# An attention block: row maxima in units of 320 and 448 keys, and another order of work where one batch hands over to the next

**Trace summary.** One profiled execution on the slowest core, in us unless ns is written; L12 is line 12 of the kernel. 1 busy time (PEld: TensorE's weight loads), 2 busy tenths in 40 slices (PEclk: granted clock), 3 DMA queues, 4 the chain that ended last, 5 costly groups with the idle time before them and its releaser, 6 DMA issues.

```text
span 4076.0 us, 84658 instructions
## 1 busy us (share of the span) xinstructions
PE 3933.8 (97%) x31730; PEld 2472.5 (61%) x31730; DVE 2217.9 (54%) x2809; ACT 2308.0 (57%) x3159; POOL 3004.5 (74%) x1639
## 2 busy tenths in 40 slices
PE   6999999999899999999989999999999999999997
PEld 3566665656656566565665656566567565656656
DVE  4555555565455555566545555556644555555552
ACT  2555555565455555556535555555654555555563
POOL 0778878777288888877728888887773888888893
PEclk9999999999999999999999999999999999999999
DMA  2000000120400000012130000002113000000004
GB/s 74 16 20 24 18 22 21 43 87 18 148 19 18 22 22 20 20 57 73 39 131 18 22 21 16 24 20 75 59 43 121 21 16 21 22 18 19 19 19 144
DMA packets 133751, 165.87 MB, mean 41 GB/s; under 512 B 61648, under 2 KB 110800, under 8 KB 132816
## 3 DMA queue, kind: packets, MB, share of 16 engines
q1 hardware_dynamic: 133328, 160.26, 12.5%
HBM read 122.17 MB, written 38.04 MB: 39 GB/s over the span
## 4 chain that ended last, share of the span: by engine, by line
PE 88%; issue 4%; DVE 3%; POOL 3%; DMA 2%; SPq 0%; ACT 0%; POOLq 0%; DVEq 0%; ACTq 0%
PE oacc L577 26%; PE scores L557 20%; PE pool_bank L495 13%; PE aux_banks L517 13%; PE pool_bank L507 7%; PE scores L656 3%; PE scores L553 3%; POOL denom L1087 3%; PE pool_bank L534 2%; DMA att_in<-att 1%; DVE maxima L864 1%; DVE turned L945 1%; DMA out<-probs 1%; PE scores L495 1%; PE scores L507 0%
## 5 line engine op out<-in xcount | busy, mean ns | idle before, releaser
L1087 POOL TENSOR_TENSOR denom<-denom,probs 128x768 f32<-128x768 f32 x1536 | 2829.3, 1842 | 568.3 <-ACT probs L756 473.3
L864 DVE TENSOR_REDUCE maxima<-aux_banks 128x2 f32<-128x768 f32 x1728 | 1657.2, 959 | 1389.1 <-PE aux_banks L517 1379.4
L756 ACT ACTIVATE probs<-scores 128x768 f32<-128x768 f32 x1728 | 1347.2, 812 | 1259.2 <-PE scores L557 1253.2
L577 PE MATMUL oacc<-probs,vals 128*64 128x384 f32 x6912 | 1277.0, 491 | 0.0
L517 PE MATMUL aux_banks<-k_hi,q_hi 64*128 64x384 f32 x3456 | 762.5, 437 | 43.2 <-DVE maxima L864 39.2
L577 PEld LDWEIGHTS oacc<-probs,vals 128*64 128x64 f32 x6912 | 471.1, 137 | 503.9 <-issue 466.8
L517 PEld LDWEIGHTS aux_banks<-k_hi,q_hi 64*128 64x128 f32 x3456 | 323.2, 184 | 693.2 <-issue 451.2
L769 ACT ACTIVATE scores<-seeds 128x768 f32<-128x768 f32 x864 | 700.1, 810 | 4.3 <-DMA out<-probs 4.3
L557 PE MATMUL scores<-q_hi,k_hi 64*128 64x384 f32 x3456 | 587.3, 335 | 22.7 <-ACT scores L769 22.6
L557 PE MATMUL scores<-q_lo,k_hi 64*128 64x384 f32 x3456 | 588.6, 335 | 0.0
L557 PE MATMUL scores<-q_hi,k_lo 64*128 64x384 f32 x3456 | 585.6, 334 | 0.0
(11 more groups left out here) (91 smaller groups left out, 1681.3 us busy)
## 6 DMA issues: line engine op xcount, KB each, us to landing
seeds<-neg_rows SPq DMA_DIRECT2D x96, 384.0 KB, 3.5
xtile<-x SPq DMA_DIRECT2D x72, 384.0 KB, 3.2
att<-o_norm SPq DMA_DIRECT2D x96, 192.0 KB, 1.9
att_in<-att SPq DMA_DIRECT2D x24, 768.0 KB, 6.3
probs<-x SPq DMA_DIRECT2D x24, 768.0 KB, 4.7
out<-probs SPq DMA_DIRECT2D x24, 768.0 KB, 5.2
neg_rows<-neg_cols SPq DMA_DIRECT2D x384, 0.8 KB
xn<-x SPq DMA_DIRECT2D x4, 1152.0 KB, 8.6
```

The costliest lines, as they stand in the source:

```text
L577: ins = mm(oacc[head(e), 0:N], vals[p % 2][:, kt, head(e)], prob(s)[:, e * N:(e + 1) * N], start=(kt == 0), stop=(kt == KT - 1))
L756: a(prob(s).rearrange("p (h n) -> p h n", n=N), scores[:, s % 2, :, 0:N], ACT.Exp, scale=SCALE).then_inc(probs_ready, 1)
L864: v.tensor_reduce(maxima[:, :, qt, kc], aux_banks[:, :, 0:N], AX.X, ALU.max).then_inc(aux_done, 1)
L1087: gp.tensor_tensor(acc, acc, prob(s), ALU.add).then_inc(added, 1)
```

**Timings so far.**

| | before |
|---|---|
| median of three runs | 4076.78 us (4074.82 to 4077.01) |
| the profiled execution's own time | 4077.72 us |
| its span in the profile | 4076.0 us |
| TensorE busy (matmul) | 3933.8 us, 97% |
| GpSimd busy | 3004.5 us, 74% |
| ScalarE busy | 2308.0 us, 57% |
| VectorE busy | 2217.9 us, 54% |
| unit reductions, L864 | 1728, 959 ns each |
| adds of the probabilities, L1087 | 1536, 1842 ns each |
| store of an output chunk, issue to landing | 5.2 us |
| load of an attention chunk, issue to landing | 6.3 us |

**Reference program.**

```python
xn = group_norm(x) * gn_w + gn_b                    # (4, 512, 2304), 32 groups
q, k, v = split(qkv_w @ xn + qkv_b)                 # 8 heads of 64 channels
weight = softmax((q * scale).T @ (k * scale))       # 2304 x 2304 for each head
a = weight @ v
return xn + proj_w @ a + proj_b
```

**Modification.** Three things are changed together. A unit of even number covers 320 keys and one of odd number 448. The attention chunks are read into raw buffers, the high and low parts have buffers of their own, and the split of the first chunk is made in quarters in the last slots of the stream; the sums of the last block are multiplied after the first chunk's projection; the seed of the next batch is written before the last chunk's outputs are saved, and the exponentials wait for the outputs and, four steps in, for the stores. VectorE's reading of the last block's sums (`take_recip`, with the transposes that turn them over) moves from the end of the stream into the projection.

```diff
+    UNIT_KEYS = (320, 448)
+    SPLIT_AT = 43
...
+        def unit_keys(kc):
+            start = kc // 2 * sum(UNIT_KEYS) + kc % 2 * UNIT_KEYS[0]
+            return slice(start, start + UNIT_KEYS[kc % 2])
...
+        proj_sb = probs[:, 0:2 * CT * N].rearrange("p (o n) -> p o n", n=N)
+
         def xres(i):
-            return probs[:, CT * N * i:CT * N * (i + 1)].rearrange("p (o n) -> p o n", n=N)
+            return probs[:, CT * N * (2 + i):CT * N * (3 + i)].rearrange("p (o n) -> p o n", n=N)
...
+        att_raw = [four(xtile[:, :, :].rearrange("p a b -> p (a b)")), att_raw1[:, :, :]]
+        att_hi = [att_hi0[:, :, :], four(k_hi[last_keys])]
+        att_lo = [att_lo0[:, :, :], four(k_lo[last_keys])]
...
+                        if blk == BLOCKS - 4:
+                            sp.wait_ge(xn_ready, XITEMS * (b + 1 if last else b + 2))
+                            sp.wait_ge(att_out, PRIMED + 16 * (BLOCKS * b + blk + 1))
+                            load_att(b, 0)
+                            load_att(b, 1)
+                        elif blk == BLOCKS - 2:
+                            sp.wait_ge(att_out, PRIMED + 16 * (BLOCKS * b + blk + 1))
+                            load_next_att(b, 0)
...
+            def load_next_att(b, tc):
+
+                sp.wait_ge(att_lo_ready, CT * (CH * b + tc + 1))
+                load_att(b, tc + 2)
...
             def projection(b):
-                sp.wait_ge(att_out, PRIMED + 16 * (BLOCKS * b + BLOCKS - 1))
-                load_att(b, 0)
-                load_att(b, 1)
-                put_block(b, BLOCKS - 1)
-
+                sp.wait_ge(pv_done, PRIMED + BSTEPS * (b + 1))
+                sp.wait_ge(added, PRIMED + ADDS * BLOCKS * (b + 1))
                 for tc in range(2):
-                    if tc == 1:
-                        sp.wait_ge(att_out, PRIMED + 16 * BLOCKS * (b + 1))
                     sp.dma_start(xres(tc), chan(x, b, tc)).then_inc(xres_in[tc], 16)
                 for tc in range(CH):
                     i = tc % 2
-                    if tc + 2 < CH:
-                        sp.wait_ge(proj_full, PJ * b + CT * (tc + 1))
-                        load_att(b, tc + 2)
+                    if tc == 2:
+                        sp.wait_ge(att_out, PRIMED + 16 * BLOCKS * (b + 1))
+                    if tc + 3 < CH:
+                        load_next_att(b, tc + 1)
+                    if tc == 0:
+                        put_block(b, BLOCKS - 1)
...
                 for e in range(2):
-                    last = mm(aux_banks[:, e, 0:N], q_hi[head(e), qt * 128:(qt + 1) * 128],
-                              k_hi[p % 2][head(e), chunk(kc)], start=True, stop=True)
+                    last = mm(aux_banks[:, e, 0:UNIT_KEYS[kc % 2]], q_hi[head(e), qt * 128:(qt + 1) * 128],
+                              k_hi[p % 2][head(e), unit_keys(kc)], start=True, stop=True)
...
-                finish(b, BLOCKS - 1, use(b, last, TAIL))
-                if not last:
-                    wait_free(pe, use(b, last, ("v", PAIRS, VG - 1)))
-
-            def projection(b):
+
+            def projection(b, last):
 
                 pe.wait_ge(wproj_lo_ready, 1)
                 for tc in range(CH):
                     i = tc % 2
+                    if tc == 1:
+                        finish(b, BLOCKS - 1, use(b, last, TAIL))
+                        if not last:
+                            wait_free(pe, use(b, last, ("v", PAIRS, VG - 1)))
...
             def exponentials(s, b):
 
+                if s == 0:
+                    act.wait_ge(out_ready, PRIMED + PJ * b)
+                if s == RING // 2:
+                    for i in range(2):
+                        act.wait_ge(stored[i], PRIMED + 16 * (CH // 2) * b)
...
-                seed(0, b)
...
-                att_high(b, 0)
+                    n = i - (PAIRS - 1) * SLOTS - SPLIT_AT
+                    if 0 <= n < CT:
+                        att_high(b, 0, slice(n, n + 1))
                 save_o(b, BLOCKS - 1)
...
+                    else:
+                        act.wait_ge(added, PRIMED + ADDS * BLOCKS * (b + 1) - (RING - 1 - n // 2))
                     a(proj_sb[:, n % 8, :], scores[:, n // 2 % 2, n % 2, 0:N], ACT.Identity,
                       bias=res_b[:, n % CT:n % CT + 1]).then_inc(proj_saved, 1)
                     if n % CT == CT - 1 and n // CT + 2 < CH:
                         att_high(b, n // CT + 2)
+                    if n == PJ - 3 and not last:
+                        seed(0, b + 1, PRIMED + PJ * b + n + 1)
...
             def batch(b, last):
-                for i in range(2):
-                    act.wait_ge(stored[i], PRIMED + 16 * (CH // 2) * b)
+                a(warm[:, :], ones[:, 0:1], ACT.Exp)
                 stream(b, last)
-                projection(b)
-
+                projection(b, last)
...
-                v.tensor_reduce(maxima[:, :, qt, kc], aux_banks[:, :, 0:N], AX.X, ALU.max).then_inc(aux_done, 1)
+                v.tensor_reduce(maxima[:, :, qt, kc], aux_banks[:, :, 0:UNIT_KEYS[kc % 2]], AX.X, ALU.max)\
+                    .then_inc(aux_done, 1)
...
-                att_low(b, 0)
+                    n = i - (PAIRS - 1) * SLOTS - SPLIT_AT - 1
+                    if 0 <= n < CT:
+                        att_low(b, 0, slice(n, n + 1))
+
+            def projection(b, last):
+                att_low(b, 1)
                 for piece in range(PIECES):
                     take_recip(b, BLOCKS - 1, use(b, last, TAIL), piece)
-
-            def projection(b):
-                att_low(b, 1)
```

More of the change, by code:

```diff
@@ L191, in attention_block_program @@
         wproj_lo = sb("wproj_lo", [128, CT, C], fp32r)
-        att_in = [sb(f"att_in{i}", [128, CT, N], fp32r) for i in range(2)]
+        att_hi0 = sb("att_hi0", [128, CT, N], fp32r)
+        att_lo0 = sb("att_lo0", [128, CT, N], fp32r)
+        att_raw1 = sb("att_raw1", [128, CT, N])
         groups = sb("groups", [128, 128])
@@ L200, in attention_block_program @@
         spare = sb("spare", [128, 1])
+        warm = sb("warm", [128, 1])
         small = sb("small", [128, 64])
@@ L223, in prob, with four @@
             return probs[:, s % RING * 2 * N:(s % RING + 1) * 2 * N]
+        proj_sb = probs[:, 0:2 * CT * N].rearrange("p (o n) -> p o n", n=N)
         def xres(i):
-            return probs[:, CT * N * i:CT * N * (i + 1)].rearrange("p (o n) -> p o n", n=N)
-        proj_sb = probs[:, 2 * CT * N:4 * CT * N].rearrange("p (o n) -> p o n", n=N)
-        att_hi = [buf[:, 0:CT * N].rearrange("p (k n) -> p k n", n=N)
-                  for buf in (k_hi[(PAIRS - 1) % 2], k_lo[(PAIRS - 1) % 2])]
+            return probs[:, CT * N * (2 + i):CT * N * (3 + i)].rearrange("p (o n) -> p o n", n=N)
+        def four(buf):
+            return buf[:, 0:CT * N].rearrange("p (k n) -> p k n", n=N)
+        last_keys = (PAIRS - 1) % 2
+        att_raw = [four(xtile[:, :, :].rearrange("p a b -> p (a b)")), att_raw1[:, :, :]]
+        att_hi = [att_hi0[:, :, :], four(k_hi[last_keys])]
+        att_lo = [att_lo0[:, :, :], four(k_lo[last_keys])]
         wproj_full = xtile[:, :, :].rearrange("p a b -> p (a b)")[:, 0:CT * C].rearrange("p (k n) -> p k n", n=C)
@@ L396, in stream @@
                     if s in PUT_AT:
-                        put_block(b, PUT_AT[s])
+                        blk = PUT_AT[s]
+                        put_block(b, blk)
+                        if blk == BLOCKS - 4:
[6 more added lines that the diff above has]
+                            load_next_att(b, 0)
                     if s % GS < GS - 1:
@@ L412, in load_att @@
                 i = tc % 2
-                sp.dma_start(att_in[i][:, :, :].bitcast(fp32), att[:, :, chunk(tc)]
-                             .rearrange("k c t -> c k t")).then_inc(att_back[i], 16)
+                sp.dma_start(att_raw[i], att[:, :, chunk(tc)].rearrange("k c t -> c k t")).then_inc(att_back[i], 16)
+            def load_next_att(b, tc):
+                sp.wait_ge(att_lo_ready, CT * (CH * b + tc + 1))
+                load_att(b, tc + 2)
             def chan(ap, b, tc):
@@ L645, in projection @@
                     i = tc % 2
+                    if tc == 1:
+                        finish(b, BLOCKS - 1, use(b, last, TAIL))
+                        if not last:
+                            wait_free(pe, use(b, last, ("v", PAIRS, VG - 1)))
                     for low in range(2):
-                        pe.wait_ge(att_lo_ready if low else att_hi_ready, CH * b + tc + 1)
-                        products = ([(wproj_hi, att_in[i])] if low
+                        pe.wait_ge(att_lo_ready if low else att_hi_ready, CT * (CH * b + tc + 1))
+                        products = ([(wproj_hi, att_lo[i])] if low
                                     else [(wproj_hi, att_hi[i]), (wproj_lo, att_hi[i])])
@@ L655, in projection @@
                                 for k in range(CT):
-                                    last = mm(scores[:, n // 2 % 2, n % 2, 0:N], w[:, k, ot * 128:(ot + 1) * 128],
```

(33 more changed lines are left out.)

**Effect.** Change in run time: -3.3%.

The changed kernel took 3941.05 us (median of four runs, 3939.92 to 3941.51) beside 4076.9 us for the kernel before on the same chip: a ratio of 0.9666, with a 95% interval of 0.9649 to 0.9682, or 136 us less. The forecast was 3972 us, with 3942 to 4012 us as its range.

A forecast was written before the change was run, and what follows sets the result against it. The prediction took TensorE, busy 97% of the span, as the bound. Seams of 59 us (48 at three seams, 11 in the last batch) and 45 us in the stream made 104 us off 4076.8: 3972 us, between 3942 and 4012.

The forecast's parts named there:

- The mechanism in the slot: Inner stream: the second unit's weight load began 0.16 us late; 320 keys end the reduction 0.15 us earlier, saving 0.10 us.
- allowed for 780: Inner stream: at most some 780 of 864 slots were expected to gain 0.10 us each.
- the discount from 78 to 45 us: Inner stream: 78 us counted as 45, for reductions delayed by VectorE's other work and slots set by GpSimd.
- my bound of 0.10 us in every slot that could gain: Inner stream: 0.10 us a slot in at most some 780 of 864 slots, 78 us.
- the seed (7.4 us): Between batches: the first scores wait 7.4 us for ScalarE's seed, which stood behind the last store.
- GpSimd (4.4): Between batches: the sums of the last block wait 4.4 us for GpSimd's adds.
- inside the projection (2.8): Inside the projection at a seam: 2.8 us go to late halves of the attention output.
- clock and a lone unit: Between batches: about 1.5 us for the low clock and the single unit around the seed's wait.
- 11 us for the last batch: Last batch: the first chunk hides at most 9 of GpSimd's 12.1 us, and 2.8 us inside the projection go: 11 us.
- The way to a slower kernel: Inner stream: the 448-key reduction outlasts the values' products, 0.15 us in 864 slots, seams give nothing: 4200 us; slower 0.02.

**Why the prediction missed its range by one microsecond: the stream was counted too low.**

**The main cause.** The kernel is 136 us faster (3941.05 beside 4076.9 us) for two separate reasons. 77 us come from the streams, the work within the four batches: VectorE's reduction of a slot's first unit of scores for the maxima ends earlier, so TensorE loads the second unit's weights behind the score products and not after them. 59 us come from the seams, the three hand-overs between batches and the end of the last one: TensorE stands idle less there, and runs more of them at the higher clock. With the new seam and equal units the kernel took 0.9854 of the time before; with VectorE reducing only 320 of 384 keys in even units, nothing else changed and TensorE's products as before, it took 0.9793.

**The mechanism in the slot: right, and right in size for one slot.** I read that the unit's two products take 0.44 us where hidden ones take 0.34, so 0.10 us a slot. In the trace after, a slot without projection weights lasts 3.21 us instead of 3.31, and the pieces of the units in one slot, in the chain of waits, go from 0.37 and 0.28 us to 0.34 and 0.20. Before, the second unit's load began together with its product in 856 of 864 slots; after, it began more than 0.12 us ahead of it in 797, where I had allowed for 780.

**The step that failed: the discount from 78 to 45 us.** I took off 33 us because other work of VectorE would delay some reductions, and because GpSimd, with 1.84 us an add, would set slots without projection weights anyway. Neither took anything off. The units' products lost 78.1 us (762.5 to 684.4 us), which was my bound of 0.10 us in every slot that could gain, and the streams 77.1. VectorE's other work stood mostly behind a slot's reductions and not ahead of them: in the kernel before only 26 of 864 first reductions began more than 0.3 us after the unit's products had ended. GpSimd is slower than TensorE in slots without projection weights (two adds of 1.84 us, where such a slot took 3.31), but the probabilities lie in a ring of eight, and TensorE goes on while GpSimd falls behind: those slots became 0.10 us shorter too. What GpSimd has not caught up by the end of a batch is paid there, and it is little. With the unequal units alone, in the old order of work, the streams became 81.2 us shorter by their own marks and the seams only 3.1 us longer; TensorE's waits for GpSimd's adds grew from 32.4 to 41.3 us in all. So I treated as a limit on every slot what is a limit on the batch. In the full change even this debt is mostly hidden, as the first projection chunk now runs ahead of the last block's sums. With those sums put back in front of it, TensorE waited 6.3 us for them at each of the three seams and 12.3 at the end, and the kernel was 34 us slower.

**The seams: the sum right, in part by luck.** I added the waits for the seed (7.4 us), for GpSimd (4.4) and inside the projection (2.8), with 1.5 for clock and a lone unit, to 16 us a seam, and 11 us for the last batch, 59 in all. Measured were 16.2, 15.8, 16.2 and 11.2 us, 59.4 in all. The terms did not come out one by one. At the first seam TensorE's idle time fell by 12.9 us (15.5 to 2.6) and not by 14.6, as a wait of 2.6 us remained ahead of the next batch's first unit. The other 3.3 us came from the granted clock, 0.91 before and 1.00 after, and not 1.5. In the last batch I took off 2.8 us of waits inside the projection, but in the kernel before the only wait of TensorE there is that of 12.1 us for GpSimd. It went down to 2.9 us, as I had counted, and the missing part came from the clock (0.89 to 0.97), where I had counted nothing.

**The way to a slower kernel did not occur.** I had feared that the reduction of 448 keys would outlast the products with the values. It takes 1.09 us, and in a slot without projection weights it ends 0.24 us before the next unit's weights are loaded (978.79 and 979.03 us). With units of 288 and 480 keys, where it takes 1.16 us, the kernel took 0.9681 of the time before, still no worse than measurement allows.

**The two durations that the slot rests on.** The loads of the score products run 0.17 us ahead of them in this case's trace, and the unit's load 0.14 us once its reduction is done. The Trainium skill, "TensorE: Matmul & The Clock Gate", section "Step-by-step: what each phase is for", says that TensorE may bring a weight load ahead of running products when row groups don't conflict or the load goes to the background weights; the trace agrees that loads run ahead. A reduction of 768 elements takes 959 ns. The Trainium skill, "VectorE: DVE Perf Modes", section "The TRN2 errata", puts an operation of VectorE from PSUM at 120 cycles and one per element at 0.96 GHz; an estimate from that page is 925 ns, and the measured 959 decides. The step of 128 elements, an estimated 0.133 us by that page, is 0.13 us here (0.96 to 0.83).

**What stays open.** Measured beside the kernel before, units and seam alone gave 88 and 60 us, 12 more than both together. The kernel before took 4084.4 us there and 4076.9 us beside the full change, so its own difference of 7.5 us enters both parts. The spans of the profiled executions are 78.2 and 51.8 us shorter than that of the kernel before, 130 us, where the full change makes its span 136.5 us shorter. The two ways to add lie on either side of the whole; a smaller effect of one part on the other is neither shown nor excluded.

**What to carry to other kernels.**

In this kernel, where a product waited for another engine to free its bank, its weight load waited too. Look at whether a load starts ahead of its product or together with it; each pair of products whose load was not ahead cost 0.1 us here. The cure can be to make the producer's part of the work smaller just where the next load comes soon, and larger where a long stretch follows: no work was saved here, and going past the point where the load is in time gave nothing. Before taking off a share of a gain because a slower engine "sets" some slots, ask how far the buffer between them reaches, and pay the debt where it falls due.

**What the runs showed of the hardware that I had not expected.**

A wait of TensorE cost more than its idle time. In the kernel with the last sums put back first, TensorE stood idle for 6.3 us from the end of the values' products. The granted clock was 0.50 from 1015.6 to 1025.8 us: it fell during the wait and rose again some 6 us after TensorE had gone on at 1019.5. Groups of four projection products took 1.65 and 1.48 us there, where they take 0.96 and 0.85; that is the level of 1.2 GHz beside 2.4. Of the 7.7 us by which this seam became longer, 4.9 are idle time (7.5 instead of 2.6 us in all) and 2.8 are the same products at the lower clock. The kernel before had this too, after its wait of 4.4 us: the granted clock was 0.50 from 1038.8 to 1045.6, and the first groups took 1.65 and 1.48 us.

The time of the units' products answers to lateness by degrees: 763.6 us with 384 keys in the first unit, 710.8 with 352, 684.4 with 320 and 688.4 with 288, while the load of the second unit begins 0.00, 0.07, 0.14 and 0.17 us ahead of its product (medians of 864).

```profile
L547 PE MATMUL aux_banks<-k_hi,q_hi 64*128 64x416 f32 (+1 forms) x3456 | 710.8, 408 | 48.3 <-DVE maxima L907 39.0
```
